# Eight early F tiles for the first 128 rows, with layer 1's operands swapped

## The diff under test

`EARLY` goes from 6 to 8. For rows 0 to 127, layer 1 takes the rows as weights and two F tiles of w1 as the moving operand of 256 columns; ScalarE copies the result out, TensorE turns it back in two transposes, and gelu reads the turned half of the bank. The low halves of w2's tiles 3 to 7 are made by DVE in place of GpSimd, which made those of tiles 3 to 5. Own semaphores count the pairs, and the loop over F tiles now counts from zero behind them.

```diff
-EARLY = 6
+EARLY = 8
 # GpSimd
             for r in range(1, TB):
                 gather(r)
-            early_w2(3)
-            early_w2(4)
             for r in range(1, TB):
                 pool.wait_ge(varf_ok, r + 1)
                 power(rsf[:, r:r + 1], vef[:, r:r + 1], rsf_ok)
-            early_w2(5)
 # ScalarE
+            def early_evict(p):
+                act.wait_ge(pair_l1, p + 1)
+                act.activation(h_out(p % 2), h_ps[p % 2][:, 0:PW], ACT.Copy).then_inc(pair_out, 1)
+            def early_gelu(p):
+                act.wait_ge(pair_turned, p + 1)
...
+                for j in range(2):
+                    f = 2 * p + j
+                    ins = act.activation(g_in(p % 2)[:, j * P:(j + 1) * P], h_ps[p % 2][:, PW + j * P:PW + (j + 1) * P], ACT.Gelu,
+                                         bias=b1c[:, f:f + 1])
+                ins.then_inc(pair_gelu, 1)
...
+            early_evict(0)
+            early_w1(4)
+            early_w1(5)
+            early_evict(1)
             early_gelu(0)
-            early_w1(4, 0)
+            early_w1(6)
+            early_w1(7)
+            early_evict(2)
             early_gelu(1)
-            early_w1(5, 1)
+            early_w2(3)
+            early_w2(4)
             early_gelu(2)
-            early_w2(3, 1)
-            early_w2(4, 0)
+            early_evict(3)
+            norm_rows(1)
+            early_w2(5)
             early_gelu(3)
-            early_gelu(4)
-            early_w1(6, 4)
-            norm_rows(1)
-            early_w2(5, 3)
             norm_rows(2)
-            early_gelu(5)
+            early_w2(6)
+            take_xgT(1)
             norm_rows(3)
-            take_xgT(1)
             take_xgT(2)
+            first_w1(0)
+            early_w2(7)
             take_xgT(3)
 # DVE
-            early_g(0)
+            early_w1(4)
+            early_w1(5)
+            early_g(0)
+            early_w1(6)
+            early_w1(7)
             early_g(1)
-            lo_w1(4, 4, 0)
-            early_g(2)
-            lo_w1(5, 5, 1)
+            early_w2(3)
             stats_rows([1])
-            early_g(3)
+            early_w2(4)
+            mean_rows([1])
+            early_g(2)
             stats_rows([2])
-            mean_rows([1])
+            early_w2(5)
             stats_rows([3])
             mean_rows([2])
-            early_g(4)
+            early_g(3)
             mean_rows([3])
-            lo_w1(6, hidden(6), 0)
-            early_g(5)
+            early_w2(6)
             split_rows(1)
+            early_w2(7)
             split_rows(2)
+            lo_w1(0, 0, 0)
             split_rows(3)
 # TensorE
+            def early_layer1(p):
...
+                w = w1_slot(2 * p)
+                for c in range(HC):
+                    mm = three(h_ps[p % 2][:, 0:PW].rearrange("p (a q) -> p a q", q=P), xg0_hi[:, c], xg0_lo[:, c],
+                               w1_hi[:, w:w + 2, c], w1_lo[:, w:w + 2, c], c == 0, c == HC - 1)
+                mm.then_inc(pair_l1, 1)
+            def early_turn(p):
+                pe.wait_ge(pair_out, p + 1)
+                for j in range(2):
+                    mm = pe.transpose(h_ps[p % 2][:, PW + j * P:PW + (j + 1) * P], h_out(p % 2)[:, j * P:(j + 1) * P], ident[:, :])
+                mm.then_inc(pair_turned, 1)
+            def early_layer2(f):
+                pe.wait_ge(pair_lo, f // 2 + 1)
+                pe.wait_ge(early_w2_ok, f + 1)
...
+            early_layer1(0)
+            early_layer1(1)
+            early_turn(0)
+            early_layer1(2)
+            early_turn(1)
+            early_layer2(0)
+            early_layer2(1)
+            early_layer1(3)
+            early_turn(2)
+            early_layer2(2)
+            early_layer2(3)
+            early_turn(3)
+            early_layer2(4)
+            early_layer2(5)
+            transpose_rows(1)
+            early_layer2(6)
+            transpose_rows(2)
+            early_layer2(7)
+            transpose_rows(3)
             layer1_at(0)
```

More of the change, by code:

```diff
@@ L174, in build @@
         xg0_raw, xg0_hi, xg0_lo = [t[:, :, :].rearrange("p c (a q) -> p (c a) q", q=P)[:, 0:HC, :] for t in (ctx_raw, ctx_hi, ctx_lo)]
[L176 to L179, removed]
+        hidden = lambda s: s % FT
+        ranks = lambda s: slice(P, BLK) if s < EARLY else slice(0, BLK)
+        w1_slot = lambda f: f % W1_SLOTS
+        w2_slot = lambda f: f % W2_SLOTS
+        PW = 2 * P
+        h_out = lambda u: g[:, u, 0:PW]
+        g_in = lambda u: g[:, u, PW:2 * PW]
         HEAD = [EARLY + 2] + [2] * (NB - 1)
@@ L231, in build @@
         early_w1_ok, early_w2_ok = sem("early_w1_ok"), sem("early_w2_ok")
+        pair_l1, pair_out, pair_turned, pair_gelu = sem("pair_l1"), sem("pair_out"), sem("pair_turned"), sem("pair_gelu")
+        pair_hi, pair_lo, ahead_l2, ahead_w1_hi, ahead_w2_hi = (sem("pair_hi"), sem("pair_lo"), sem("ahead_l2"), sem("ahead_w1_hi"),
+                                                                sem("ahead_w2_hi"))
         w1_hi_ok, w1_lo_ok, w2_hi_ok, w2_lo_ok = sem("w1_hi_ok"), sem("w1_lo_ok"), sem("w2_hi_ok"), sem("w2_lo_ok")
@@ L333, in early_w1 @@
             def early_w1(s):
-                pool.wait_ge(w1_hi_ok, s + 1)
+                pool.wait_ge(ahead_w1_hi, s + 1)
                 pool.tensor_tensor(w1_lo[:, w1_slot(s)], w1_raw[:, :, s * P:(s + 1) * P], f32(w1_hi[:, w1_slot(s)]),
@@ L338, in early_w2 @@
             def early_w2(s):
-                pool.wait_ge(w2_hi_ok, s + 1)
+                pool.wait_ge(ahead_w2_hi, s + 1)
                 pool.tensor_tensor(w2_lo[:, w2_slot(s)], w2_raw[:, s, :], f32(w2_hi[:, w2_slot(s)]),
@@ L439, in less_mean, with hi_w1, hi_w2 @@
                                    bias=nmr[:, t:t + 1]).then_inc(xadj_ok, 1)
-            def hi_w1(s, f, slot):
-                act.activation(w1_hi[:, slot], w1_raw[:, :, bass.ds(f * P, P)], ACT.Copy).then_inc(w1_hi_ok, 1)
-            def hi_w2(s, f, slot):
+            def hi_w1(s, f, slot, done=w1_hi_ok):
+                act.activation(w1_hi[:, slot], w1_raw[:, :, bass.ds(f * P, P)], ACT.Copy).then_inc(done, 1)
+            def hi_w2(s, f, slot, done=w2_hi_ok):
                 act.activation(w2_hi[:, slot], w2_raw[:, bass.ds(f, 1), :].rearrange("p a h -> p (a h)"),
-                               ACT.Copy).then_inc(w2_hi_ok, 1)
+                               ACT.Copy).then_inc(done, 1)
             for b in range(-1, B - 1):
@@ L464, in _ @@
                 for s in AHEAD_W1[nb]:
-                    hi_w1(s, s, w1_slot(s))
+                    hi_w1(s, s, w1_slot(s), ahead_w1_hi)
                 for s in AHEAD_W2[nb]:
-                    hi_w2(s, s, w2_slot(s))
+                    hi_w2(s, s, w2_slot(s), ahead_w2_hi)
                 hi_xT(nb, 0)
@@ L513, in _, with early_w1 @@
             act.activation(xg0_hi, row_bank(0)[:, :].rearrange("p (k t) -> p k t", k=HC), ACT.Copy).then_inc(xgT_hi_ok, 1)
[L515 to L524, removed]
+            def early_w1(f):
+                act.wait_ge(pair_l1, (f - W1_SLOTS) // 2 + 1)
+                hi_w1(f, f, w1_slot(f), ahead_w1_hi)
@@ new lines, in early_w2 @@
+            def early_w2(f):
+                act.wait_ge(ahead_l2, f - W2_SLOTS + 1)
+                hi_w2(f, f, w2_slot(f), ahead_w2_hi)
+            def early_evict(p):
[3 more added lines that the diff above has]
+                act.wait_ge(pair_turned, p + 1)
+                if p >= 2:
+                    act.wait_ge(pair_lo, p - 1)
+                for j in range(2):
[3 more added lines that the diff above has]
+                ins.then_inc(pair_gelu, 1)
@@ L526, in step, with first_w1 @@
+            def first_w1(s):
+                act.wait_ge(pair_l1, EARLY // 2 if EARLY % W1_SLOTS == 2 else EARLY // 2 - 1)
+                hi_w1(s, s, s)
             def step(s, f, u_):
                 n1, n2 = (hidden(s + 1), hidden(s + 2)) if isinstance(s, int) else (f + 1, f + 2)
-                if not isinstance(s, int) or s + 2 < EARLY + NB * FT:
+                if not isinstance(s, int) or s + 2 < NB * FT:
                     act.wait_ge(l1_done, s + 1)
                     hi_w1(s + 2, n2, u_)
-                ahead = isinstance(s, int) and s >= EARLY and n1 == 0
@@ L533, in step @@
-                if ahead and s + 1 < EARLY + NB * FT:
+                ahead = isinstance(s, int) and n1 == 0
+                if ahead and s + 1 < NB * FT:
                     gelu(s + 1, n1, 1 - u_, ranks(s + 1))
-                if not isinstance(s, int) or s + 1 < EARLY + NB * FT:
-                    act.wait_ge(l2_done, s)
+                if not isinstance(s, int) or s + 1 < NB * FT:
+                    if not isinstance(s, int) or s >= 1:
+                        act.wait_ge(l2_done, s)
@@ L541, in step @@
                     gelu(s + 1, n1, 1 - u_, ranks(s + 1))
+            early_evict(0)
+            early_w1(4)
+            early_w1(5)
+            early_evict(1)
             early_gelu(0)
-            early_w1(4, 0)
```

(118 more changed lines are left out.)

## What the kernel has to compute

```python
# B=4, S=512, H=512, F=2048; 8 experts x 128 rows = 1024 rows
x = x + xattn(layernorm(x), ctx_1024, Wq, bq, Wk, bk)
xf = layernorm(x).reshape(-1, H)
...                                   # top-2 routing, dest = expert*CAP + pos
buf = zeros((E * CAP, H)).at[dest_m].set(xf[token_idx], mode='drop')
h = gelu(buf @ w1.T + b1, approximate=False) @ w2.T + b2
...                                   # weight by the router, add back
return x + out
```

## The kernel as it stood

| what | value |
|---|---|
| median of 3 runs | 298.54 us (297.09 to 298.69) |
| the profiled execution | 296.52 us |
| its span | 294.8 us |
| TensorE busy | 277.4 us, 94% of the span |
| DVE busy | 190.8 us, 65% |
| ScalarE busy | 135.7 us, 46% |
| GpSimd busy | 75.7 us, 26% |

### Its profile

The page is one execution under the profiler, slowest core; times in us unless marked ns, Lnnn a source line. Parts: engine busy times, 40 slices in busy tenths (PEclk is TensorE's granted clock), DMA queues, the critical chain, the costliest instruction groups (busy, mean ns, idle before and its releaser), DMA issues.

```text
span 294.8 us, 4066 instructions
## 1 busy us (share of the span) xinstructions
PE 277.4 (94%) x1356; PEld 221.3 (75%) x1356; DVE 190.8 (65%) x447; ACT 135.7 (46%) x241; POOL 75.7 (26%) x82
## 2 busy tenths in 40 slices
PE   6789999998998998899999999999999999999992
PEld 2557678767666796798888888888888888888871
DVE  2789999699599869669555444376774354444441
ACT  4567837836735345655846243333333332432400
POOL 3235482591541157413700000003300000000023
PEclk9999999999999999999999999999999999999999
DMA  6993954962972141500100000000200000000002
GB/s 189 332 360 123 322 223 140 392 241 74 387 254 103 42 158 39 145 1 1 10 2 0 2 0 0 0 0 36 109 1 0 0 0 0 0 0 0 0 28 116
DMA packets 14592, 28.23 MB, mean 96 GB/s; under 512 B 1320, under 2 KB 2088, under 8 KB 14576
## 3 DMA queue, kind: packets, MB, share of 16 engines
q1 hardware_dynamic: 13120, 24.02, 23.1%
q0 software_dynamic: 1456, 4.00, 4.4%
HBM read 21.59 MB, written 6.43 MB: 95 GB/s over the span
## 4 chain that ended last, share of the span: by engine, by line
PE 69%; DVE 13%; DMA 9%; ACT 3%; issue 2%; POOL 1%; SPq 0%; POOLq 0%; ACTq 0%
PE E L954 10%; PE E L956 10%; PE E L955 10%; PE X L954 6%; PE X L956 6%; PE X L955 6%; PE P L956 5%; PE P L955 5%; PE P L954 5%; DMA ctx_raw<-in_ctxT 3%; DMA xrow<-in_x 3%; DVE attT_lo L657 2%; DVE xrow L648 1%; PE P L980 1%; DMA out<-xrow 1%
## 5 line engine op out<-in xcount | busy, mean ns | idle before, releaser
L489 ACT ACTIVATE att<-E,b1c 128x512 f32<-128x512 f32 (+2 forms) x38 | 23.6, 620 | 64.3 <-PE E L956 64.1
L391 POOL DMA_INDIRECT out<-xrow,id_put x8 | 8.5, 1066 | 135.4 <-DVE xrow L876 134.1
L445 ACT ACTIVATE w_hi<-w_raw 128x512 fp32r<-128x512 f32 (+1 forms) x38 | 23.8, 629 | 36.6 <-PE P L956 36.2
L832 DVE TENSOR_TENSOR w_lo<-w_raw,w_hi 128x512 fp32r<-128x512 f32 x32 | 22.0, 689 | 15.7 <-ACT w_hi L445 15.7
L827 DVE TENSOR_TENSOR w_lo<-w_raw,w_hi 128x512 fp32r<-128x512 f32 x34 | 23.3, 686 | 6.4 <-ACT w_hi L442 6.1
L323 POOL TENSOR_TENSOR xT_lo<-xT_raw,xT_hi 128x512 fp32r<-128x512 f32 x16 | 20.3, 1287 | 20.5 <-ACT xT_hi L412 20.5
L954 PE MATMUL E<-attT_hi,w_hi 128*128 128x512 f32 (+1 forms) x64 | 23.9, 374 | 1.0 <-DVE attT_lo L767 1.0
L955 PE MATMUL E<-xT_lo,w_hi 128*128 128x512 f32 x64 | 24.9, 389 | 0.0
L954 PE MATMUL E<-xT_hi,w_hi 128*128 128x512 f32 x64 | 24.9, 389 | 0.0
L956 PE MATMUL E<-xT_hi,w_lo 128*128 128x512 f32 x64 | 24.9, 389 | 0.0
L840 DVE CAST q_hi<-att 128x512 fp32r<-128x512 f32 (+2 forms) x19 | 7.3, 386 | 26.7 <-ACT att L489 26.7
(11 more groups left out here) (253 smaller groups left out, 701.8 us busy)
## 6 DMA issues: line engine op xcount, KB each, us to landing
xT_raw<-in_xT SPq DMA_DIRECT2D x4, 1024.0 KB, 5.4
xrow<-in_x SPq DMA_DIRECT2D x4, 1024.0 KB, 7.7
w_raw<-in_w1T SPq DMA_DIRECT2D x4, 1024.0 KB, 10.0
w_raw<-in_w2T SPq DMA_DIRECT2D x4, 1024.0 KB, 12.9
out<-xrow SPq DMA_DIRECT2D x16, 256.0 KB, 2.9
ctx_raw<-in_ctxT SPq DMA_DIRECT2D x3, 512.0 KB, 4.3
ctx_raw<-in_ctxT SPq DMA_DIRECT2D x2, 256.0 KB, 3.8
wqk_raw<-in_wqkT SPq DMA_DIRECT2D x1, 256.0 KB, 3.1
```

What stands on the lines that cost most here:

```text
L391: pool.indirect_dma_start(out_rows[:, :], bass.IndirectOffsetOnAxis(ap=id_put[:, r:r + 1], axis=0), xg[:, r, :], None, bounds_check=N - 1, ...
L445: act.activation(w2_hi[:, slot], w2_raw[:, bass.ds(f, 1), :].rearrange("p a h -> p (a h)"), ACT.Copy).then_inc(w2_hi_ok, 1)
L489: act.activation(g[:, slot, cols], h_ps[slot][:, cols], ACT.Gelu, bias=b1c[:, bass.ds(f, 1)]).then_inc(gelu_ok, 1)
L832: dve.tensor_tensor(w2_lo[:, slot], w2_raw[:, bass.ds(f, 1), :].rearrange("p a h -> p (a h)"), f32(w2_hi[:, slot]), ALU.subtract).then_inc ...
```

## Measured

Slower: a run takes 3.1% more time than it did.

The changed kernel takes 308.12 us (median of 4 runs, 303.96 to 311.0) where the kernel before takes 297.81 (median of 4, 295.69 to 298.69). The ratio is 1.031 with a 95% interval of 1.0186 to 1.0435: slower, by 1.9 to 4.4%. Part of the executions, of the kernel before above all in the rounds with the experiments, took some per cent longer, most of them at a lower mean clock, and all ratios leave these out.

A forecast was written before the change was run, and what follows sets the result against it. TensorE was not taken as the bound in the stretch before layer 1 of rows 128 to 511. Delay 1.7 + 4.0 - 0.6, about 5.1 us, less 2.7 gain gave +2.4: 300.9 us, between 298.3 and 302.6.

The forecast's parts named there:

- The gain: Later layers for rows 0 to 127: cheaper layer-1 matmuls and three fewer layer-2 matmuls for each of two F tiles, about 2.7 us.
- The normalisation of row tile 2 some 1.7 us later: Early stretch: DVE's w2 low halves and wider gelu splits, against a shorter cast, delay this normalisation by some 1.7 us.
- The ladder of two rungs: Turns of row tiles 2 and 3 wait behind layer 2 of F tiles 6 and 7: 2.0 us a rung, 0.6 overlapping.
- DVE's new w2 halves as part of the price: Five low halves of w2 come to DVE, 0.69 us each; three ahead of the last row's statistics cost 2.1 us.
- the DVE casts of gelu's output would be short: A DVE cast that took 1.35 us while GpSimd made low halves should now be short.
- The case that it named for the other side: DVE runs ahead with GpSimd out of the way, w2 halves are ready early, ladder shrinks to one us; kernel 296.8 us.

## Afterwards

### Why the prediction was wrong

It said slower and named waits that are there, but put the loss at 2.4 us, 300.9 in all with a range up to 302.6, and the kernel took 308.12. Two stretches are told apart here: the stage, from the first early layer-1 matmul to layer 1 of the 384 rows, and the tail behind it. The main cause of the slowdown is the order of the work in queues that run in program order: the three gathered row tiles, whose arrival ends the stage, were put behind work on the early F tiles that itself waits for round trips. With the same instructions, the gathered rows put first on ScalarE, DVE and TensorE, the stage fell from 26.54 to 19.94 us, stage and tail from 199.88 to 191.59, 8.3 of the 8.7 us that the change costs in the traces, and the ratio to the kernel before from 1.031 to 1.0066. Up to 1.5 of the 8.3 can be the clock's, which fell behind a wait of 2.29 us for the first gelu in the changed kernel and did not behind one of 2.28 us in the other. With the gelu table loaded early, where the clock held there in both orders, the same reordering took the stage from 24.91 to 19.35 us and the ratio from 1.0218 to 1.0083.

In the traces the change cost 8.7 us where 2.4 were forecast. Of the 6.3 us between them, 3.1 came ahead of the normalisation of row tile 2, 1.5 between it and the end of the stage, and 1.7 were gain that did not come.

- *The gain: two more finished F tiles save about 2.7 us later on.* Right in mechanism and in size, as long as the clock holds: behind the stage the program took 174.33 us before, 171.65 with the gathered rows first. The changed kernel itself got only 1.0, because its first ten layer-1 matmuls of 384 columns ran at half clock, 0.32 us apart in place of 0.17.
- *"The normalisation of row tile 2 some 1.7 us later."* This step failed first. It was 16.74 us into the stage where it had been 11.90, 4.8 later. The estimate added up DVE's work and took each piece as ready when its turn came. In the trace, row tile 1's statistics began 11.04 us into the stage in place of 6.84: ahead of them in DVE's queue stood the subtraction for w2's tile 3, which waited for ScalarE's copy, which waited for layer 2 of F tile 0, which waited for a gelu behind a table load of 1.28 us. The diff does not show the load: earlier it ran in ScalarE's idle time, and now two copies of layer-1 results stand ahead of the first gelu and the load behind them. Loading the table early, with one column of gelu ahead of the first copy, took TensorE's wait for the gelu from 2.29 to 0.86 us, and the clock did not fall there; the statistics then began 8.11 us into the stage and that normalisation 13.81, 2.9 of the 4.8 us earlier. The Trainium skill, page "ScalarE: Activation LUTs", section "What ACT_TABLE_LOAD costs", gives about 1283 ns for such a load, which the trace confirms, and some 1380 ns more for a drain; here the copy ended at 110.05, the load started at 110.07 and the gelu at 111.36, so no drain is to be seen.
- *The ladder of two rungs, 4.0 us less 0.6 of overlap: the turns of row tiles 2 and 3 stand behind layer 2 of F tiles 6 and 7, each of which waits for ScalarE's copy and DVE's subtraction of a w2 tile.* Right as a mechanism, and too small: from the normalisation of row tile 2 to layer 1 of the 384 rows it took 9.80 us in place of 4.93, 4.9 more where 3.4 were forecast. With turns 2 and 3 moved ahead on TensorE alone, the stage was 3.6 us shorter; the second fall of the clock then came only behind the stage.
- *The clock.* The sum had no term for it, and it was the largest thing left out. With throw-away matmuls in TensorE's waits and the order untouched the granted clock stayed at 1.00, and stage and tail were 4.0 us shorter, 2.4 in the stage and 1.5 in the tail. These 4.0 overlap with the other parts, since a better order also shortens the late waits: for the low halves of w2's tiles 6 and 7 from 1.80 and 2.54 us to 1.58 and 0.27. The Trainium skill, page "TensorE: Matmul & The Clock Gate", section "What's actually happening", names two states of the engine's clock gate, 1.2 and 2.4 GHz; the trace agrees, with 0.50 from 113 to 115 us and from 130 to 135, 1.00 from 116 to 129, and nothing lasting between.
- *DVE's new w2 halves as part of the price.* Their order cost time; that their engine did is not shown. With GpSimd making them, three of them ahead of the powers (one over the standard deviation) that the gathered rows wait for, the stage grew to 29.30 us. That the DVE casts of gelu's output would be short with GpSimd out of the way was right: 0.28 to 0.29 us, where one had taken 1.35 before.
- *The case that it named for the other side, at 296.8 us: DVE runs ahead and the ladder shrinks.* It did not happen: DVE sat idle before the subtraction for tile 7 for 2.62 us, waiting for ScalarE's copy.

A further 2.9 us of the profiled difference lie ahead of the stage, where TensorE's work is the same; over all eight kernels that part took 102.8 to 107.0 us, the longer the later a transfer of the context ended ScalarE's wait for it (11.11 to 13.66 us). Why the transfer's end varies is open. Also open is whether eight tiles can win: with order and table load mended, the stage is still 2.5 us longer than before and eats the gain.

### What to carry to other kernels

When work is put into idle time of an engine, write down for every queue what stands ahead of the item that ends the stage, and whether each of these waits for another engine: a sum of busy times does not see a queue that stands still. Put the chain that ends the stage first in every queue, and the filling work where it can wait. And before a table function, see what stands just ahead of it: a load that was hidden can come onto the path when an activation of another kind moves in.

### What the runs showed of the hardware

In the changed kernel the granted clock fell to 0.50, that is 1.2 GHz, behind waits of TensorE of 2.29 and 2.54 us. A 512-wide matmul then stood 0.43 us from the next in place of 0.23, a 256-wide one 0.21 in place of 0.12, a 384-wide one 0.32 in place of 0.17. The fall can come late: with only the turns of row tiles 2 and 3 moved ahead, TensorE had waits of 1.05, 0.98 and 0.77 us, packed work began at 127.03 at 0.17 us a matmul, and only from 127.84 on did it run at 0.32, for about 3.3 us. The kernel before had waits of 0.58, 0.81 and 1.05 us in its stage and kept 1.00.

The length of a wait alone did not decide it. With the gathered rows put first TensorE waited 2.28 us ahead of the same matmuls and the clock stayed at 1.00. For the low half of w2's tile 6, the changed kernel waited 1.80 us and kept 1.00; with the gelu table loaded early it waited 1.79 us, and the clock fell to 0.50. What else decides is not shown.
